# GpSimd's count at four barriers, and the place of three waits and orders, in an eight-layer kernel

**Profile.** One profiled execution on the slowest core, in us unless ns is written; L12 is line 12 of the kernel. 1 busy time (PEld: TensorE's weight loads), 2 busy tenths in 40 slices (PEclk: granted clock), 3 DMA queues, 4 the chain that ended last, 5 costly groups with the idle time before them and its releaser, 6 DMA issues. The chain is left out here.

```text
span 1931.3 us, 46920 instructions
## 1 busy us (share of the span) xinstructions
PE 1542.5 (80%) x16703; PEld 1135.5 (59%) x16703; DVE 1153.2 (60%) x3234; ACT 849.0 (44%) x1633; POOL 569.4 (29%) x782
## 2 busy tenths in 40 slices
PE   5779799999878887789997868788889589431992
PEld 3646566666455665568886545455555389331992
DVE  5755577777467656545653457687877344464344
ACT  2422355565511114434442325466666378201783
POOL 4111011111111112432220321113333446376464
PEclk9979799999989998889997888699998589755996
DMA  4000222222079500000000100222322044121334
GB/s 180 1 1 1 67 58 56 59 57 59 6 229 325 189 1 1 0 3 3 4 3 2 67 1 1 66 66 73 82 70 61 25 113 132 68 88 43 88 92 149
DMA packets 84685, 125.00 MB, mean 65 GB/s; under 512 B 17328, under 2 KB 70576, under 8 KB 82928
## 3 DMA queue, kind: packets, MB, share of 16 engines
q1 hardware_dynamic: 75824, 104.30, 18.5%
q0 software_dynamic: 8640, 17.78, 2.6%
HBM read 67.47 MB, written 55.59 MB: 64 GB/s over the span
## 5 line engine op out<-in xcount | busy, mean ns | idle before, releaser
L1559 DVE TENSOR_REDUCE small<-ps 128x8 f32<-128x1024 f32 (+1 forms) x256 | 312.0, 1224 | 108.8 <-PE ps L1339 70.4
L1482 ACT ACTIVATE scr<-ps 128x1024 f32<-128x1024 f32 x256 | 262.4, 1025 | 212.1 <-PE ps L1314 120.8
L244 POOL TENSOR_TENSOR rstd<-vare,neghalf 128x4 f32<-128x4 f32 (+1 forms) x72 | 63.3, 879 | 414.2 <-DVE vare L223 413.7
L1352 PE MATMUL ps<-scr 128*32 128x256 f32 x2048 | 171.7, 409 | 0.2 <-ACT scr L1482 0.2
L2906 POOL DMA_INDIRECT results<-scr x142 | 136.4, 960 | 98.1 <-DVE scr L2893 49.8
L1301 PEld LDWEIGHTS ps<-scr_r 32*128 32x128 f32 x1024 | 81.3, 193 | 140.0 <-issue 72.6
L2840 PE MATMUL ps<-scr 128*128 128x128 f32 x1136 | 153.0, 279 | 0.0
L1301 PE MATMUL ps<-scr_r 32*128 32x256 f32 x1024 | 134.7, 341 | 22.7 <-ACT scr L1482 12.5
L1332 PE MATMUL ps<-scr_r 32*128 32x256 f32 x1024 | 136.4, 348 | 10.1 <-DMA scr_r<-scr_r 5.6
L2840 PEld LDWEIGHTS ps<-scr 128*128 128x128 f32 x1136 | 141.6, 196 | 0.0
L2886 DVE TENSOR_TENSOR scr<-ps,scr 128x256 f32<-128x256 f32 x142 | 60.3, 425 | 130.3 <-ACT scr L2877 124.7
(11 more groups left out here) (416 smaller groups left out, 3495.7 us busy)
## 6 DMA issues: line engine op xcount, KB each, us to landing
scr_r<-scr_r SPq DMA_DIRECT2D x512, 64.0 KB
rows_m<-kinds SPq DMA_DIRECT2D x8, 2064.0 KB, 30.1
rows_f<-kinds SPq DMA_DIRECT2D x8, 2064.0 KB, 73.7
scr<-results SPq DMA_DIRECT2D x32, 256.0 KB
scr<-rows_m SPq DMA_DIRECT2D x71, 64.5 KB
scr<-rows_f SPq DMA_DIRECT2D x71, 64.5 KB
scr<-in_l3m SPq DMA_DIRECT2D x1, 3072.0 KB, 9.9
results<-scr POOLq DMA_INDIRECT x142
```

The lines of the kernel that those rows point to most:

```text
L244: pool.tensor_tensor(k.rstd[:, 0:self.J], k.vare[:, 0:self.J], k.neghalf[:, 0:self.J], ALU.pow).then_inc(self.e["rstd_ready"].sem, 1)
L1352: ins = pe.matmul(ps[32 * r:32 * r + 32, 6, col:col + 256], Vp[:, c % 2, 4 * kt + r, at:at + 32], PT[:, g % 2, r, kt * 256:kt * 256 + 256] ...
L1482: act.activation(PT[:, g % 2, 2 * x:2 * x + 2, :], ps[:, 4:6, :], ACT.Exp).then_inc(e["prob_ready"].sem, 1)
L1559: dve.tensor_reduce(nf[:, half, 0:blocks, at:at + 2].rearrange("p q a -> p a q"), ps[:, 2 * (p % 2):2 * (p % 2) + 2, :].rearrange("p a (q ...
```

**Timings so far.**

| what | value |
|---|---|
| median of three runs | 1925.83 us |
| profiled execution: time, span | 1933.14 us, 1931.3 us |
| TensorE busy (share of the span) | 1542.5 us (80%) |
| VectorE busy | 1153.2 us (60%) |
| ScalarE busy | 849.0 us (44%) |
| GpSimd busy | 569.4 us (29%) |
| linear attention: TensorE (L527) waits for VectorE (L610) | 15.8 us, 7 times |
| 530 to 735 us (routed FFN): TensorE busy, granted clock | 168.88 of 205 us, 0.95 |
| 1070 to 1165 us (ternary FFN): TensorE busy, granted clock | 72.81 of 95 us, 0.87 |
| `space`, the power on GpSimd (L2701), two of them | 1.05 and 1.04 us |

**Reference program.**

```python
x = x + linear_attention(layernorm(x))       # L0: phi = elu + 1, 16 heads of 8
x = x + swiglu_int8(layernorm(x))            # L0
x = x + softmax_attention(layernorm(x))      # L1
x = x + grouped_routed_moe(layernorm(x))     # L1: 16 experts, 4 chosen, and a shared expert
x = x + gated_delta_rule(layernorm(x))       # L2: 2 heads of 64
# L2, the ternary FFN:
h = gelu(einsum('bsd,fd->bsf', layernorm(x), ternary(W1)) + b1)
x = x + einsum('bsf,df->bsd', h, ternary(W2)) + b2
# L3: normalises twice (its own norm inside), three halting steps of the same blocks
x = x + mixed_attention_ssm_moe(layernorm(x))   # 8 experts, 2 chosen
x = x + moe(layernorm(x))                       # 8 experts, 2 chosen
```

**Patch.** At the barrier behind four phases (the attention of L3, its two sorted expert phases and the phase between them) GpSimd counts itself with a plain semaphore increment and does not drain. The power `space`, which stood between two groups of sends, is gone from both places. In the routed FFN TensorE waits for the free bank 6 in front of the product that writes it, and no longer in front of the gate and up products. In the ternary FFN the normalising stage runs three turns behind and not two, on VectorE, TensorE and ScalarE. In linear attention TensorE multiplies keys and values before it turns the heads' output of an earlier block, and ScalarE takes the keys before it copies that turned output.

```diff
@@ run
             if n < len(self.phases) - 1:
-                eng.drain().then_inc(self.phase_end, 1)
+                if name in ph.get("landed", ()):
+
+                    eng.sem_inc(self.phase_end, 1)
+                else:
+                    eng.drain().then_inc(self.phase_end, 1)
@@ class TwiceNorm(Norm):
-    lag = (1, 1, 2)
+    lag = (1, 1, 3)
@@ phase_linear_attention, pe
             if there(it):
                 queries(it)
+                keys_values(it)
             if there(it - 2):
                 turn(it - 2)
-            if there(it):
-                keys_values(it)
             if there(it - 1):
                 uses(it - 1)
@@ phase_linear_attention, act
             if there(it):
                 feature(it, eq, rq, ps[:, 0, :], "q_ready", "q_read", "phq_ready")
+                four = lambda ap: ap.rearrange("p (b t c) -> p b t c", b=2, t=2)
+                feature(it, four(ek), four(rk), kpart(0), "kv_ready", "k_read", "phk_ready")
             if there(it - 2):
                 wait(act, "o_turned", it - 2)
                 wait(act, "proj_ready", it - 3)
                 act.activation(oT, ps[:, 6, :], ACT.Copy).then_inc(e["oT_kept"].sem, 1)
             if there(it):
-                four = lambda ap: ap.rearrange("p (b t c) -> p b t c", b=2, t=2)
-                feature(it, four(ek), four(rk), kpart(0), "kv_ready", "k_read", "phk_ready")
                 wait(act, "prod_ready", it - 1)
@@ phase_ffn, pe, gu
-            if c < routed:
-                if c:
-                    pe.wait_ge(e["spread_read"].sem, e["spread_read"].at(it, c))
-                else:
-                    if begun(it):
-                        pe.wait_ge(e["spread_read"].sem, e["spread_read"].at(it - 1))
             x = k.XT[:, bass.ts(it, BLK)]
             s = 2 * (c % 2)
             ins = pe.matmul(ps[:, s, :], gate[:, c * P:(c + 1) * P], x, start=True, stop=True)
...
             if c < routed:
                 pe.wait_ge(e["widened"].sem, e["widened"].at(it, c + 1))
+                if c:
+                    pe.wait_ge(e["spread_read"].sem, e["spread_read"].at(it, c))
+                elif begun(it):
+                    pe.wait_ge(e["spread_read"].sem, e["spread_read"].at(it - 1))
                 for j in range(4):
                     ins = pe.matmul(ps[:, 6, j * P:(j + 1) * P], wide[:, it % 2, c, j * P:(j + 1) * P],
@@ phase_ffn, pe and act
-            staged_by((2,), (0,), pe, NBLK, lambda it, stages: body(it, lambda s: stages() if s == 0 else None), late)
+            staged_by((3,), (0,), pe, NBLK, lambda it, stages: body(it, lambda s: stages() if s == 0 else None), late)
...
@@ phase_attention; phase_sorted_experts and phase_between in the same way
-    k.add_phase(pool=pool, pe=pe, act=act, dve=dve, sp=sp)
+    k.add_phase(pool=pool, pe=pe, act=act, dve=dve, sp=sp, landed=("pool",) if sort else ())
@@ send_last
         self.send(pool, b, 0)
-        self.space(pool)
         pool.wait_ge(o["second_named"].sem, o["second_named"].at(0))
@@ class Dispatch
-    def space(self, pool):
-
-        two = self.k.two
-        pool.tensor_tensor(two[2][:, 0, :], two[1][:, 0, :], self.k.neghalf[:, 0:4], ALU.pow)
@@ phase_between, pool
-                if b == NBLK + 1:
-                    d.space(pool)
```

More of the change, by code:

```diff
@@ L813, in act @@
         if lag:
-            staged_by((2,), (0,), act, NBLK, lambda it, stages: body(it, lambda s: stages() if s == 0 else None), late)
+            staged_by((3,), (0,), act, NBLK, lambda it, stages: body(it, lambda s: stages() if s == 0 else None), late)
         else:
@@ L2909, in pool @@
             landed(pool, j)
-    k.add_phase(sp=sp, pe=pe, act=act, dve=dve, pool=pool)
+    k.add_phase(sp=sp, pe=pe, act=act, dve=dve, pool=pool, landed=("pool",))
 class Gathered:
@@ L3002, in pool @@
         d.all_sent(pool)
-    k.add_phase(sp=sp, dve=dve, pe=pe, act=act, pool=pool)
+    k.add_phase(sp=sp, dve=dve, pe=pe, act=act, pool=pool, landed=("pool",))
 def phase_last_rows(k, g, out):
```

**Predicted.** Stages between all-engine barriers were taken as bound by the engine ending each; savings of 15 + 7 + 2 + 10 + 2 = 36 us off 1926 gave 1890 us, range 1870 to 1911.

**After the run.** The kernel now needs 3.1% less time.

The changed kernel took 1865.36 us (median of four runs, 1863.63 to 1871.93), the kernel before 1929.57 us (four runs, 1912.32 to 1936.49): a ratio of 0.9687, 95% interval 0.9616 to 0.9757.

A forecast was written before the change was run, and what follows sets the result against it.

The forecast's parts named there:

- The wait for bank 6: Routed FFN: moving TensorE's wait behind two gate and up products covers most of 19.5 us of waits; 15 us saved.
- The lag in the ternary FFN: Ternary FFN: three turns' lag hides GpSimd's chain, but TensorE then sets the pace about 1 us a turn lower; 7 us.
- The keys in front: Linear attention: keys fill idle time while VectorE's chain through turn and projection still closes the turn; 2 us saved.
- The drains: Four barriers: GpSimd's drains, 18.0 us in all, grow with indirect DMAs since the last drain; 10 us counted as saved.
- The discount of 8 us: Program's end: part of the drains' 18 us may be paid there, so only 10 were counted.
- strongest counter-case: No gain: 218 undrained DMAs cost 18 us at the end, FFNs lose the waits' gain to lower clock; near 1922 us.
- The two dropped powers: GpSimd's serial chain: two powers of about 1.05 us each dropped; 2 us saved.

**Why the forecast had the direction and missed the size.**

The forecast was 36 us off, in five terms; the kernel lost 64 us. The main cause is that four independent parts of the change each relieve the engine that ends their stage. Between the two traces, which are 66 us apart, their stages gave 17.6 us (the wait for bank 6 moved behind the gate and up products), 12.9 (the lag of three turns), 9.4 (the keys in front of the turn) and 15.1 (no drain of GpSimd's behind the last three stages): 55 us. The other 11.6 us lie in L3's attention: 1.0 is its drain, the rest went with a higher granted clock and was not forecast.

Made alone in the kernel before, against 1929.8 us, the four parts gave 16.4, 15.6, 11.1 and 24.3 us in this order, 67.4 together. About 7 us of the last are not the drains' (below). The largest that is a mechanism of its own is the bank wait: its stage fell from 524.7 to 506.4 us with it alone and to 507.1 with everything.

**The wait for bank 6, counted at 15 us.** Right in mechanism and size: the gate and up products need nothing of the bank into which TensorE turns the routing weights. Its wait for that bank fell from 19.5 to 5.3 us, and the stage gave 17.6 us; the 3 us beyond that row were not traced.

**The lag in the ternary FFN, counted at 7 us.** Right in mechanism, mis-sized. VectorE did wait for GpSimd's chain in each turn, and the wait of 30.1 us fell to 1.3. But the forecast let TensorE take over only about 1 us a turn lower. With the lag of three alone, turns of 9.95 us became 8.05 us: 1.9 us a turn, 13 us in seven turns. The seven matmul rows of such a turn (1097.38 to 1104.99 us) add up to 8.8 us, since they overlap in the trace; from that sum a turn would be only about 1 us below the old one.

**The keys in front, counted at 2 us.** This step failed. It said that VectorE's chain through turn and projection would still close the turn, with the keys filling idle time. The chain did close the turn, but the keys' products stood on it: TensorE ran them in the program's order, so 1.89 us of keys lay between the turn and the projection that uses it. From VectorE's division to its addition of the projection it was 5.04 us before and 3.36 us with the keys in front, and that part alone gave 11.1 us, of which 8 to 9 us show in its own stage.

**The drains, counted at 10 of 18 us.** Right in the cost at the barriers: it grows with the indirect DMAs since the last drain. With a second drain put in the middle of each expert stage, only 35 scatters and not 71 lay before the barrier, and its drain took 2.91 us and not 5.84. The discount of 8 us for a payment at the program's end was wrong. With the drains alone taken away the last three stages fell by 16.0 us. The forecast's strongest counter-case, that all 218 indirect DMAs are paid behind the last addition with 18 us, did not come about either. The end behind the last barrier took 24.1 us before and 24.3 us after, and these are GpSimd's drains in it, before and after (ns, start in us):

```profile
L3053 POOLq DRAIN  x1: 1376/1376/1376, 1927.5 to 1927.5; - x1
...
L3046 POOLq DRAIN  x1: 1779/1779/1779, 1861.2 to 1861.2; - x1
```

The second has 218 indirect DMAs since the last drain and takes 1.78 us, 0.40 more than the first, which has none. It begins 22 us behind the last scatter; at the barriers it was 1.4 to 1.7 us. What clears the cost in that time no run shows.

What the barrier needs is that the data landed, and GpSimd awaits the DMAs' semaphores for that. The Trainium skill (Perfetto Trace Analysis, DMA Instruction — SWDGE) states that the reported end of such an instruction is the end of descriptor generation and not of the data's movement; the trace agrees, with 0.96 us for a scatter's own row and 2.2 us to its landing.

**The two dropped powers, counted at 2 us.** Not seen, and no run dropped them alone. In the phase between the sorted experts GpSimd's last send starts 109.7 us into the stage without the power and 110.5 us with it (the changed kernel, and the kernel before with only the drains taken away), but the stage takes 113.7 and 113.4 us. With the drain gone it no longer ends with GpSimd. Its end in the changed kernel, in the chain that ended last:

```profile
1722.62 0.63 ACT scr L2787
1723.25 1.67 ACTq L187
1724.93 0.04 SPq L2819
```

ScalarE's first weights, which wait for VectorE's tables, and ScalarE's drain end it.

**What was not forecast: about 10 us in L3's attention.** The forecast had the clock only as a loss. Without these 10 us the changed kernel would have taken about 1875 us (an estimate, 1865 and 10). This stage took 337.9 us before and 326.3 after. No part of the change is needed for it: in three further executions of the same instructions (one of them without the drain of 1.0 us at the end) it took 332.9, 326.4 and 326.4 us. The same counter-case had the clock going the other way, with a busier TensorE; the FFNs' clocks were 0.97 before and after in the routed one and 0.89 and 0.91 in the ternary one. The Trainium skill (TensorE: Matmul & The Clock Gate, Part 1: The HAM clock gate) calls the warm-up of this clock variable from run to run. The traces here show the like for falls late in the kernel, with 326 to 338 us for one stage; the warm-up itself was not compared.

One thing stays open. The kernel without drains was faster by 24.3 us over its runs, its last three stages account for 16, and the attention's own drain for 1. The rest can only lie where it runs the same instructions as the kernel before. The granted clock over the whole kernel was 0.890 to 0.897 in its four runs and 0.883 to 0.890 in the eight beside them. Why the two builds differ there in most runs was not settled, so some of the measured 64 us may belong to the placement of the clock's falls and not to the work taken away.

**What to carry to other kernels.**

Look for what stands in series on an in-order engine between a result and its use: work that needs neither is moved in front of the wait, and a wait is put at the instruction that writes what it guards. Read a turn from the start of one instruction to the start of the next of the same kind; summed busy times of overlapping matmuls overstate it (8.8 against 8.05 us here). At a barrier behind many indirect DMAs, ask whether the wait for their landing already says what the barrier needs; here it stood in for GpSimd's drain at four barriers, where no other write of GpSimd's was left to await.

**What the runs showed of the hardware that was not expected.**

A drain of GpSimd right behind indirect DMAs took about 0.082 us for each of them issued since its last drain: 12 gave 1.03 us, 35 gave 2.91, 64 gave 5.27, 71 gave 5.84. In the phase between, the first of the 64 was issued some 95 us before the drain and still counted. But it is not a debt that has to be paid: without the drains, the plain increment took 0.05 us, no later stage was longer for it, and the drain at the program's end, 22 us behind the last of 218 indirect DMAs, took 1.78 us and not 18.

One stage of the same instructions took 326 to 338 us, with the other engines' busy times unchanged, and its length went with its granted clock: 0.84 over the stage at 337.9 us, 0.86 at 336.1 (the bank wait moved alone), 0.87 at 332.9 and 331.0, 0.89 to 0.90 at 325.7 to 326.4. Where two kernels are compared by one profile each, 10 us of such a kernel can be that.
